# GpSimd adds the two halves of E for 46 of the 105 items, sums go in short bursts picked by what is ready, product ring of 18

### Which function is being tuned?

```
e = jnp.stack([tbl_0[ids[:, 0]], ..., tbl_39[ids[:, 39]]], axis=1)   # (2048, 40, 64)
p, q = e[:, rowidx], e[:, colidx]                # the 780 pairs i < j of 40 fields
z = jnp.einsum('bie,fie,bif->bi', p, param, q)   # param: (64, 780, 64)
h = jnp.concatenate([z, dense_ctx], axis=1)      # 780 + 16 columns
h = jnp.maximum(h @ W_top1 + b_top1, 0.0)        # 796 -> 512
h = jnp.maximum(h @ W_top2 + b_top2, 0.0)        # 512 -> 256
y = h @ W_top3                                   # 256 -> 1
```

### Which lines change?

Four things change together.

- GpSimd adds the two halves of E of 46 quads in place in `prod`, and such an item then needs one sum. 22 of them are added half by half (128x256 each), in the place of spacers behind the gathers of couples 9 to 19; the other 24 (items 69 to 98) behind all gathers, 128x512 each.
- The bursts are made of whatever is ready, to 8 sums that fill the four quadrants twice: an added item counts as ready 7 items after its own, others 3 items. There are 19 bursts with 144 sums, behind items 7, 14, 19, 24, 29, 35, 38, 44, 48, 53, 59, 63, 71, 72, 81, 87, 93, 100 and 104. Sixteen have 8 sums; those behind items 38, 72 and 104 have 6, 5 and 5. Eighteen take 2 rounds and the one behind item 24 takes 3: 39 rounds.
- `prod` has 18 slots for 12. The one-hot matrices and the spread ids lie in its slots 12 to 17 until product 12.
- GpSimd waits for each product before it adds, and TensorE waits for `added` before a burst with such items.

```
-W_ITEMS, PROD_RING, ONEHOTS, STAGES = 32, 12, 8, 7
-BURST, SUM_LAG = 8, 3
+W_ITEMS, PROD_RING, ONEHOTS, STAGES = 32, 18, 8, 7
+ONEHOT_SLOT, IDS_SLOT = 12, 16
+SUM_LAG, ADD_LAG = 3, 7
+ADD_BEHIND, ADD_FROM, ADD_WINDOW, ADDS_EACH = 5, 3, 6, 2
...
+def plan_adds():
+    adds, a = {}, ADD_FROM
+    for n, F in enumerate(F for F in range(COUPLES) if F not in LOOKED_COUPLES):
+        adds[F] = []
+        if n >= ADD_BEHIND:
+            quads = [m for m in range(a, a + ADD_WINDOW) if ITEMS[m].kind == "quad"]
+            adds[F] = [quads[(2 * i + 1) * len(quads) // (2 * ADDS_EACH)] for i in range(ADDS_EACH)]
+            a += ADD_WINDOW
+    quads = [m for m in range(a, FIRST_LAST) if ITEMS[m].kind == "quad"]
+    return adds, [m for i, m in enumerate(quads) if i % 5 != 4]
...
+    for n in list(range(FIRST_LAST + 1)) + [NI - 1] * NI:
+        at_end = n == NI - 1
+        ready = [m for m in left if at_end or m <= n - (ADD_LAG if m in ADDED else SUM_LAG)]
+        now = chosen(ready, at_end)
...
             for n, F in enumerate(GATHERED_COUPLES):
...
+                halves = [(m, t) for m in ADDS[F] for t in range(2)]
+                for y in range(2 * BLOCKS):
...
+                    now = halves[y * len(halves) // 4:(y + 1) * len(halves) // 4]
+                    for m, t in now:
+                        if t == 0:
+                            pool.wait_ge(prod_ready, m + 1)
+                        both = prod[:, m % PROD_RING, :, t, :]
+                        pool.tensor_tensor(both[:, 0, :], both[:, 0, :], both[:, 1, :], ALU.add).then_inc(added, 1)
...
+            for m in LATE_ADDS:
+                pool.wait_ge(prod_ready, m + 1)
+                both = prod[:, m % PROD_RING, :, :, :].rearrange("p h t b -> p h (t b)")
+                pool.tensor_tensor(both[:, 0, :], both[:, 0, :], both[:, 1, :], ALU.add).then_inc(added, 2)
...
             def reduce(x):
-                a, b = BURSTS[x]
-                pe.wait_ge(prod_ready, b)
+                items, g = BURSTS[x][1], GROUPS[x]
+                pe.wait_ge(prod_ready, max(items) + 1)
+                if any(n in ADDED for n in items):
+                    pe.wait_ge(added, 2 + 2 * max(ADDED.index(n) for n in items if n in ADDED))
```

More of the change, by code:

```diff
@@ L87 @@
-FIRST_LAST = GROUP_ENDS[FULL_GROUPS - 1]
+FIRST_LAST = min(n for n in range(NI) if ITEMS[n].kind == "last")
 FIRST_ITEM = [min(n for n in range(NI) if max(f // 2 for f in ITEMS[n].fields) >= F) for F in range(COUPLES)]
 CHUNKS = [(0, 2), (2, 4)] + [(a, min(a + 4, NI)) for a in range(4, NI, 4)]
-def plan_bursts():
[L94 to L99, removed]
@@ new lines, with sums_of, slots, chosen @@
+ADDS, LATE_ADDS = plan_adds()
+ADDED = sorted(sum(ADDS.values(), []) + LATE_ADDS)
+def sums_of(n):
+    return 1 if ITEMS[n].kind == "single" or n in ADDED else 2
+def plan_bursts():
+    left, bursts, places, groups = list(range(FIRST_LAST)), [], {}, []
+    free, half_free, g = [SLOTS] * 4, None, 0
+    def slots(items):
+        singles = sum(ITEMS[n].kind == "single" for n in items)
+        return len(items) - singles + (singles + (half_free is None)) // 2
+    def chosen(ready, at_end):
+        doubles, ones = ([n for n in ready if sums_of(n) == k] for k in (2, 1))
+        room = sum(free)
+        sets = [sorted(doubles[:d] + ones[:8 - 2 * d]) for d in (4, 3, 2, 1, 0) if d <= len(doubles) and 8 - 2 * d <= len(ones)]
+        fitting = [items for items in sets if slots(items) == room or slots(items) + 4 <= room]
+        if fitting:
+            return fitting[0]
+        if at_end or room < 8 and slots(ready) >= room:
+            now = ready[:8] if at_end else ready
+            while slots(now) > room:
+                now = now[:-1]
+            return now
+        return []
+    for n in list(range(FIRST_LAST + 1)) + [NI - 1] * NI:
+        at_end = n == NI - 1
+        ready = [m for m in left if at_end or m <= n - (ADD_LAG if m in ADDED else SUM_LAG)]
+        now = chosen(ready, at_end)
+        if not now:
@@ L133, in plan_sums @@
-    return places
-PLACES = plan_sums()
+                v = min((v for v in range(4) if free[v]), key=lambda v: (load[v], free[v] if sums_of(m) == 2 else -free[v], v))
+                row = ROWS_PER_SLOT * (SLOTS - free[v])
+                free[v] -= 1
+                half_free = (v, row) if single else half_free
+            places[m] = (v, row)
+            load[v] += sums_of(m)
+            left.remove(m)
+        bursts.append((n, now))
+        groups.append(g)
+        if not any(free):
+            free, half_free, g = [SLOTS] * 4, None, g + 1
@@ L264, in build @@
         prod_ready = sem("prod_ready")
+        added = sem("added")
         reduced = sem("reduced")
```

122 lines of the change are left out of this document (50 added, 72 removed).

### Where does the old version spend its time?

One profiled execution on the slowest core, in us unless ns is written; L12 is line 12 of the kernel. 1 busy time (PEld: TensorE's weight loads), 2 busy tenths in 40 slices (PEclk: granted clock), 3 DMA queues, 4 the chain that ended last, 5 costly groups with the idle time before them and its releaser, 6 DMA issues.

```text
span 207.7 us, 4160 instructions; the slowest of 8 cores (206.7 to 207.7 us)
## 1 busy us (share of the span) xinstructions
PE 196.4 (95%) x1470; PEld 119.5 (58%) x1470; DVE 134.5 (65%) x139; ACT 44.9 (22%) x119; POOL 95.1 (46%) x130
## 2 busy tenths in 40 slices
PE   6699799999988989999999999999999998999995
PEld 5375446466463652755646376463756655648682
DVE  1798698769495592794939679296794949630000
ACT  3315627333033030403030033100304000010032
POOL 3898888888888888888881000000000000000000
PEclk9789999999999999999999999999999999999999
DMA  5999914447995143251433324040000000000000
GB/s 94 258 273 357 319 47 126 120 120 201 284 279 144 59 129 116 32 200 33 122 124 107 104 84 125 0 126 3 0 3 0 0 0 5 0 0 3 0 0 0
DMA packets 9102, 20.75 MB, mean 100 GB/s; under 512 B 2301, under 2 KB 2574, under 8 KB 9082
## 3 DMA queue, kind: packets, MB, share of 16 engines
q1 hardware_dynamic: 6570, 18.19, 27.9%
q0 software_dynamic: 2048, 2.10, 5.8%
q10 hardware_dynamic: 464, 0.19, 0.6%
HBM read 20.48 MB, written 0.00 MB: 99 GB/s over the span
## 4 chain that ended last, share of the span: by engine, by line
PE 77%; DVE 9%; issue 9%; DMA 2%; SPq 1%; DVEq 1%; ACT 0%; ACTq 0%
PE T L480 37%; PE z L500 21%; DVE prod L422 9%; PE turn L450 7%; PE turn L511 3%; PE T L511 2%; DMA looked_tables<-tbl 2%; PE turn L460 2%; PE T L497 2%; PE z L450 2%; PE T L550 2%; SPq L291 1%; PE T L556 0%; PE turn L514 0%; PE T L514 0%
## 5 line engine op out<-in xcount | busy, mean ns | idle before, releaser
L422 DVE TENSOR_TENSOR prod<-T,p 128x1024 f32<-128x1024 f32 x95 | 110.3, 1217 | 44.8 <-PE T L480 31.5
L480 PE MATMUL T<-pT,w 64*128 64x256 f32 x780 | 103.0, 392 | 3.1 <-DVE prod L422 1.9
L480 PEld LDWEIGHTS T<-pT,w 64*128 64x128 f32 x780 | 74.4, 186 | 29.8 <-issue 25.8
L332 POOL DMA_INDIRECT stage<-tbl,idx x64 | 61.7, 964 | 12.9 <-POOL spacer L342 9.0
L500 PE MATMUL z<-prod,consts_sb 128*32 128x512 f32 x380 | 47.1, 595 | 0.0
L342 POOL TENSOR_TENSOR spacer<-spacer 128x200 f32<-128x200 f32 x61 | 32.8, 537 | 1.1
L364 ACT COPY pT<-turn 128x256 f32<-128x256 f32 x17 | 6.3, 372 | 102.2 <-PE turn L460 74.7
L500 PEld LDWEIGHTS z<-prod,consts_sb 128*32 128x32 f32 x380 | 12.1, 109 | 28.1 <-issue 28.1
L370 ACT COPY p<-turn 32x256 f32<-32x256 f32 x68 | 24.7, 363 | 0.8
L405 DVE TENSOR_SCALAR onehot<-looked_ids_sb,row_of_sb 128x512 f32<-128x512 f32 x32 | 18.2, 641 | 3.2 <-issue 3.2
L450 PE MATMUL turn<-onehot,looked_tables 125*64 125x256 f32 x96 | 14.1, 428 | 2.5 <-issue 1.6
(11 more groups left out here) (37 smaller groups left out, 47.2 us busy)
## 6 DMA issues: line engine op xcount, KB each, us to landing
w<-param SPq DMA_DIRECT2D x25, 512.0 KB, 3.8
looked_tables<-tbl SPq DMA_DIRECT2D x8, 224.0 KB
w_sb<-w SPq DMA_DIRECT2D x7, 256.0 KB
stage<-tbl,idx POOLq DMA_INDIRECT x64
w<-param SPq DMA_DIRECT2D x2, 256.0 KB
w_sb<-w SPq DMA_DIRECT2D x1, 512.0 KB
looked_tables<-tbl SPq DMA_DIRECT2D x8, 26.0 KB
w<-param SPq DMA_DIRECT2D x1, 128.0 KB, 3.3
```

The lines of the kernel that those rows point to most:

```text
L332: pool.indirect_dma_start(out=stage[:, n % STAGES, c, x, :], out_offset=None, in_=tables[f][:, :], in_offset=bass.IndirectOffsetOnAxis(ap= ...
L422: dve.tensor_tensor(to, sums, ps, ALU.mult).then_inc(prod_ready, 1)
L480: mm = pe.matmul(T[:, ring(n) + WIDE * t + B * h:ring(n) + WIDE * t + B * (h + 1)], w[rows, n % W_ITEMS, P * h:P * (h + 1)], values, start ...
```

### How fast was the old version?

| | us |
|---|---|
| median of 3 runs | 209.56 (209.24 to 214.73) |
| profiled execution, its own time | 209.23 |
| its span on the slowest core (core 1) | 207.7 |
| spans of the 8 cores | 206.7 to 207.7 |
| TensorE busy | 196.4 (95%) |
| VectorE busy | 134.5 (65%) |
| GpSimd busy | 95.1 (46%) |
| granted TensorE clock, mean of a core | 0.991 to 1.000 |

### What did the forecast say?

TensorE was taken as the bound over a cycle, VectorE inside its second half. From a 207.7 us span, +1.6 - 11.4 + 1.4 - 4.0 + 0 gave 195.3, with time outside it 197 us; range 193.5 to 199.5 (0.62).

### Faster or slower?

Change in run time: -4.2%.

| | before | after |
|---|---|---|
| median | 209.77 us (209.24 to 214.73, 4 runs) | 200.92 us (200.66 to 201.30, 4 runs) |
| ratio, 95% interval | | 0.958 (0.956 to 0.961) |
| profiled execution | 209.23 us | 200.68 us |
| span, slowest core | 207.7 us | 199.0 us (cores 1 and 7) |
| spans of the 8 cores | 206.7 to 207.7 | 195.0 to 199.0 |

Some executions, like the one of 214.73 us here, are longer with a lower granted clock on a few cores, whatever the kernel; the ratios are taken without them.

The account below looks back on a forecast made before the run.

Parts of the forecast that it names:

- What bounds the kernel: TensorE over a whole cycle, VectorE inside its second half; a round costs 0.86 us and a burst 0.13 more.
- The bursts, -11.4 us: Behind couple 11's transposes: ten bursts of 39.1 us become fifteen of 2 rounds at 1.85, 27.8 us.
- changes of work, +1.4: Five bursts more and only one transposes directly behind a burst in place of three: 7 x 0.2 us.
- product waits, -4.0: TensorE's waits for VectorE's products, from item 27 on, go from 10.3 to 6.3 us with shorter stretches.
- The adds: GpSimd's adds hold up nothing: 0.68 us a half, 1.36 a late one; slack 0.2 us first burst, 3.6 last.
- Up to couple 11's transposes, +1.6 us: First third: gathers' step grows from 1.67 to 1.82 us, over 11 steps 1.6 us; couple 11's gather sets this point.
- Gathers land later still: Rival: couples 10 and 11 get their data 3 us later still, 200 us; chance 0.05.
- Products slow down: Rival: longer adds on `prod` slow VectorE's products to 1.25 us (200) or 1.40 us (205); chance 0.08.
- short bursts pack badly: Rival: two rounds cost more in filling and emptying quadrants, 19 bursts give +6.3, so 203 us; chance 0.09.
- GpSimd falls behind: Rival: bursts from item 14 on wait for GpSimd's adds, transposes too through the gathers, 200 to 224 us; chance 0.12.
- My 2.1: GpSimd rival's break-even: equal time with before at a half add h of about 1.04 us, late adds taking 2h.
- h = 0.9: GpSimd rival's case of half adds at 0.9 us, adds ending at 87 + 92h: 200 us.

Follow-up runs that it names:

- no_adds: The changed kernel with the tower's weights loaded behind all item weights and no item added on GpSimd, short bursts kept (190 sums, 54 rounds): 207.98 us, ratio 0.992.
- long_bursts: The changed kernel with the tower's weights loaded behind all item weights, same adds, bursts up to 16 sums, 23 product and 16 weight slots: 200.02 us, ratio 0.956.
- slower_late_adds: The changed kernel with the tower's weights loaded behind all item weights and two 128x200 spacers behind each of the 24 late adds: 207.55 us.

### Why was the prediction right, and where it was short?

**What bounds the kernel.** Right. That rounds cost, not sums, and that small waits for products hide in stretches that look busy, is borne out by `no_adds` and `long_bursts`, and by bursts of five sums, which take the same 1.92 us as those of eight (177.09 and 155.31 above). One reading of mine was off without harm: the gathers' 2048 packets hold 2.10 MB, so a packet is 1 KB, four rows and not one; 32 packets a gather is right.

**The bursts, -11.4 us; changes of work, +1.4; product waits, -4.0.** Right as a sum: -14.0 was forecast from couple 11's transposes to the end of the bursts, and it is 107.5 against 121.5, -13.9. Only one of the three was measured alone, the 1.86 us of a burst (1.85 forecast).

**The adds.** 0.74 and 1.27 us against 0.68 and 1.36. The slower step of the gathers is 1.87 us (54.09 to 55.96), not 1.82. No product beside them was slower: 1.13 us apart, as ever. The Trainium skill, "SBUF — State Buffer", section "SBUF: two separate sides", has it so for a VectorE operation with neither two SBUF inputs nor a two-port mode. A product has one input in PSUM, and the traces agree. The last burst was not held up. The first with adds, behind item 14, had less to spare than my 0.2 us: on core 4 it waited 1.61.

**Up to couple 11's transposes, +1.6 us.** This is the step that failed; it measures 5.3 on core 7. On core 3, whose clock stayed, couple 11 stands at 64.52, which is +1.3, near my 1.6, though not by the gather that I named: no core waited for couple 11's, and the whole delay came from couple 10's. I saw that the gathers of couples 10 and 11 would be late, and that couple 10 would absorb what TensorE gained, and took this for a loan without interest. I counted only when the data comes, and left out what TensorE's idle time does to TensorE. The wait was about what I had (3.1 us on the slowest core), but behind it the clock was at half for most of 8 us, and that cost 3.0: 2.2 in the 20 records, 0.6 in the burst and 0.2 in the transposes. That is 3.0 of the 3.7 us of miss. Some 0.4 more is that GpSimd was late from the start on that core (its 21st gather at 37.23 us in place of 36.85), and 0.3 I can't place.

The granted clock was in the views that I had read, at 1.00 throughout that stretch, and the sum took this for given. But the trace of the kernel before has such a fall too, at its start, where TensorE stops several times. On core 1 its clock from 8 to 16 us, behind an idle time of 1.64, was 0.79:

```profile
8.00:16.00 8.00, 7.79 (x57) 5.91 (x59) 8.00 (x15) 1.32 (x5) 7.29 (x10) 0.79 0.99 276
```

How long a wait was did not settle it alone. In the changed kernel core 0 lost its clock after 2.02 us, and core 3 kept it after 2.35. In the Trainium skill, "TensorE: Matmul & The Clock Gate", section "HAM oscillation — how this bites in real kernels", a wait for DMA between groups of matmuls makes the array start the next group cold, at 1.2 GHz. The traces here agree, on seven cores of eight in the changed kernel.

**The rivals.** "Gathers land later still" named the right place, with 200 and a chance of 0.05, but the wrong price: the data was not 3 us later, the clock was. "Products slow down" and "short bursts pack badly" did not come. "GpSimd falls behind" did not either. `slower_late_adds` shows that there is an edge, between 1.7 and 2.2 us for a late add. My 2.1 was another point, where the time equals the one before with slow half adds as well, and no run tested it. Two numbers there do not follow from the prediction's own terms: its formula gives 196 us for h = 0.9, not 200, and no product waits and no late gathers give 189, not 191.

### What carries over to other kernels?

A wait that an engine used to hide becomes visible once that engine gets faster, and on TensorE it can cost more than its length (here 3.0 us behind a wait of 3.1), because the matmuls behind it may run at half the clock; when you cost a new wait there, work out what the stretch behind it would take at half as well. Ask of each filler on a queue what paces on it: here the adds stood in the place of spacers, and 0.2 us for each delayed gathers that were sharing the DMA engines with a load that nobody needed for another 100 us. And of a pipeline with a ring between two engines, read start-to-start times of whole stretches: 1.3 us in 8 were missing without one listed wait.

### What did the runs show of the hardware?

- Once the items run (from 20 us on), the granted clock of a core fell from 2.4 to 1.2 GHz behind idle times of TensorE of 2.0 to 3.8 us in three kernels, whether it had waited for a DMA or for GpSimd; it stayed behind one of 2.35, and where seven unread matmuls filled the wait. Single idle times up to 1.9 us (`long_bursts`, behind item 14) did not do it in the profiled executions. In the first 16 us shorter ones were enough, 1.05 to 1.64 us on cores 1, 3 and 4 of the kernel before.
- GpSimd's float32 add of two different operands took 0.74 us for 256 columns and 1.27 for 512, so 2.1 ns a column between them; a buffer added to itself took 0.53 for 200 and 0.68 for 290, 1.7 ns a column; VectorE's products from PSUM and SBUF beside it kept their 1.13 us.
- Sums of 128x32 weights over 512 columns in four quadrants cost 0.86 us a round in bursts of 2 rounds as of 4, 5 and 6.
